# The seams of a linear-attention and mixture-of-experts layer: load order, bias rows on POOL, scatter waits and holding products

## The chip, the cores and the metric

One core of a Trainium2 chip runs the whole program. The time is device microseconds of one launch. Five engines work side by side: TensorE (PE; its weight loads are listed as PEld), VectorE (DVE), ScalarE (ACT), GpSimd (POOL) and SyncE (SP). SP issues nearly all DMAs; POOL issues the indirect ones, in which every row goes to an address of its own. Engines wait for each other by semaphores alone, and each takes its instructions in the order in which they are written.

## What is computed

The input x has 4096 tokens of 256 channels. Cut to what matters:

```
z   = layernorm(x)
q   = z@Wq + bq;  k = z@Wk + bk;  v = z@Wv + bv        # 8 heads of 32
Q,K = elu(q)+1, elu(k)+1
x   = x + (Q @ (K^T v)) / (Q @ sum(K))                 # linear attention
z   = layernorm(x)
p   = softmax(z @ gate_w.T)                            # 8 experts, the best 2, renormalised
x   = x + sum over the two of p_e * (relu(z @ w1_e.T + b1_e) @ w2_e.T + b2_e)
```

The hidden layer of an expert is 1024 wide.

## The kernel before, in words

**Three stages, 8 groups of 512 tokens each in the first two.** Stage 1 normalises a group (`slot1` on DVE), transposes it on PE (`turn1`), copies the transposes out on ACT (`zt_copy`), projects keys and queries (`project`) and adds up K^T z over all groups. The projections end as an exponential on ACT (`k_tile`, `q_chunk`) and a combining step on DVE (`k_fin`, `q_fin`). The bias of the keys enters as a product of a row of ones with three bfloat16 rows (`kbias`), which DVE makes by five dependent steps and three copies.

**Weights beside it.** The 16 expert weights of 1 MiB each are loaded in stage 1 and split into a float16 high half and a float16 low half. ACT squares each one first (`w_square`, to find its size), DVE makes a scale of it, ACT rounds the high half (`round_piece`) and DVE makes the low half (`low_half`). The last three, 13 to 15, are rounded and completed after stage 2. The last two lie in a staging buffer, `stage`.

**Between stages 1 and 2** ACT and DVE copy the sums out, PE turns them (`turn_sums`) and multiplies them with Wv, and both engines copy the result into a block-diagonal matrix (`kv_bd`).

**Stage 2** divides numerators by denominators, adds x, normalises again, finds the two experts of each token and its place among their rows (`slot2` on DVE, `rank` and `logits` on PE), and POOL scatters each group's rows to memory by expert with eight indirect DMAs (`scatter`, line 465), four times 128 tokens for two experts.

**Stage 3** takes the rows back in tiles of one expert: 32 tiles of 256 rows (pairs), then 8 of 128 (singles). SP loads a tile's rows (`load_rows`), ACT and DVE split them into a high and a low half (`split_hi`, `split_lo`), PE transposes both (`turn_rows`), ACT copies them (`zin_copy`), PE runs the first layer in 48 products (`layer1`, line 1317), DVE and ACT make the hidden halves (`hidden`, `hi_part`), PE runs the second layer (`layer2`), and POOL adds the rows to the output. `staged` writes out the first four tiles and loops over the rest: at each number it calls every step with its lag, in the order given. For PE that is layer 1 of the tile before, the transposes of this tile, layer 2 of the tile two before.

The order around the change is written by hand on each engine. Four places matter:

- SP's first thirteen loads stand in one queue: x of group 0, Wk, Wv, bk, bv, Wq, bq, gate, b1, weight 0, x of group 1, weights 1 and 2. ACT and PE wait for all eight parameters at once (`params_in`), and `slot` on ACT squares weight 0 ahead of group 0's `zt_copy`.
- After stage 1, ACT waits for the sums, and rounds halves 11 and 12 only when its copies into `kv_bd` are done. PE waits for `b1_read` before the numerators.
- After stage 2, DVE waits for `all_sent`, which POOL raises behind the last scatter in its instruction stream, and makes three low halves. PE, ACT and DVE each load eight expert numbers into registers first (`expert_of`, line 319).
- `keep_warm` gives PE products whose results nobody reads: 64 at the start, nine of 512 columns before stage 3.

Of the kernel before, what the change touches and what calls it, by code (L numbers as in the profile page):

```python
# [21 lines left out]
ALU = mybir.AluOpType  # L22
# [27 lines left out]
def staged(eng, n, steps, turn=2, alike=None):  # L50
# [29 lines left out]
def attention_moe(nc, x, wq, bq, wk, bk, wv, bv, gate_w, w1, b1, w2, b2, out):  # L80
# [37 lines left out]
    with ExitStack() as ctx:  # L118
# [124 lines left out]
        hx = sb("hx", [P, 4, 2, TS])  # L243
        hhi = sb("hhi", [P, 2, HC, TS], F16)
        hlo = sb("hlo", [P, 2, HC, TS], F16)
        b2_sb = sb("b2_sb", [P, E, C])
        yu = sb("yu", [P, 2, C])
        yv = sb("yv", [P, 2, C])
        y = sb("y", [P, 2, 2, C])

# [17 lines left out]
        all_sent = sem("all_sent")  # L268
# [8 lines left out]
        NPARAM = 8  # L277
# [48 lines left out]
        def _(sp):  # L326
# [5 lines left out]
            sp.dma_start(wkv_sb[:, :, 0], wk).then_inc(params_in, 16)  # L332
            sp.dma_start(wkv_sb[:, :, 1], wv).then_inc(params_in, 16)
            sp.dma_start(bk_sb[:], bk.partition_broadcast(P)).then_inc(params_in, 16)
            sp.dma_start(bv_ext[:, :, 0:D], bv.rearrange("(o h d) -> o h d", o=1, d=D)).then_inc(params_in, 16)
            sp.dma_start(wq_sb[:], wq).then_inc(params_in, 16)
            sp.dma_start(bq_sb[:], bq).then_inc(params_in, 16)
            sp.dma_start(gw_sb[:], gate_w).then_inc(params_in, 16)
            sp.dma_start(b1_sb[:], b1).then_inc(params_in, 16)
            load_w(0)  # L340
            sp.dma_start(xr[:, 1].rearrange("p j c -> p (j c)"), x_v[1]).then_inc(x_in[1], 16)
            load_w(1)
            load_w(2)
# [92 lines left out]
        def _(pool):  # L436
# [18 lines left out]

            def scatter(i, u):
# [37 lines left out]
        def _(act):  # L494
# [37 lines left out]
            def q_chunk(i, u, f):  # L532
                g = 2 * i + u
                if f == 0 and not early(i, 1):
                    act.wait_ge(qt_out[u], 16 * i)
                act.wait_ge(q_psum, CC * g + f + 1)
# [5 lines left out]
            def slot(g):  # L542
# [7 lines left out]
                w_square(ahead[0])  # L550
                if b >= 0:
# [8 lines left out]
                for n in ahead[1:]:  # L560
# [827 lines left out]
```

## Time and profile before

| | |
|---|---|
| median of three runs | 666.14 us (665.0 to 666.33) |
| profiled execution | 666.19 us, its span 664.4 us |
| busy in the span: PE, DVE | 580.9 us (87%), 482.8 us (73%) |
| busy in the span: ACT, POOL | 320.4 us (48%), 185.0 us (28%) |
| mean granted clock of PE | 0.911 of full |
| moved by DMA | 68.98 MB, mean 104 GB/s |

The span runs from the first to the last instruction of the profiled execution; what lies around it is 1.8 us. Stage 1 reaches to about 112 us, stage 2 to about 223, and the first tile of stage 3 is multiplied from 244 us on. A busy PE is not PE at its peak, since it can be busy at half clock: the share of the granted clock stands beside it.

### The profile page before, as it was taken

What the parts mean: (1) busy time and instruction counts of PE and PEld (TensorE: products, weight loads), DVE (VectorE), ACT (ScalarE), POOL (GpSimd) and SP (SyncE); (2) the same over time, 40 slices, a digit from 0 to 9 for tenths busy, and PEclk for the clock granted to TensorE, in tenths of its full rate; (3) what the DMA queues carried; (4) which work ended last, traced back from release to release, by engine and by line L of the source; (5) the groups of instructions that cost most, each with busy time, mean ns of one, the idle gap of its engine ahead of it and who ended that gap; (6) DMA issues with size and microseconds to landing.
All of it is one profiled execution on the core that took longest, in us unless ns stands there. A gap on an engine that the chain in (4) does not pass through costs nothing.

```text
span 664.4 us, 15210 instructions
## 1 busy us (share of the span) xinstructions
PE 580.9 (87%) x4255; PEld 447.8 (67%) x4256; DVE 482.8 (73%) x1301; ACT 320.4 (48%) x569; POOL 185.0 (28%) x154
## 2 busy tenths in 40 slices
PE   4999999586773148999999999999999999999992
PEld 4777777476773026778787777777777777776771
DVE  6699995799988816676777777777767676766671
ACT  2798996344232214454544444444444544444440
POOL 1000000027777810223232313131313232223122
PEclk8999999767665558999999999999999999999998
DMA  8857714548753451232332322332323232223100
GB/s 293 348 193 287 283 65 155 176 155 278 222 201 130 152 172 28 41 50 50 48 56 44 56 45 49 56 46 52 48 49 48 49 47 33 35 34 50 24 3 1
DMA packets 30151, 68.98 MB, mean 104 GB/s; under 512 B 5408, under 2 KB 16544, under 8 KB 27936
## 3 DMA queue, kind: packets, MB, share of 16 engines
q1 hardware_dynamic: 16672, 51.18, 22.7%
q0 software_dynamic: 13440, 17.32, 15.0%
q8 instruction: 19, 0.31, 0.2%
q14 instruction: 20, 0.16, 0.1%
HBM read 41.40 MB, written 28.13 MB: 105 GB/s over the span
## 4 chain that ended last, share of the span: by engine, by line
PE 58%; POOL 3%; DVE 3%; DMA 2%; issue 2%; ACT 1%; SPq 0%; DVEq 0%; POOLq 0%; ACTq 0%
PE ps L1317 28%; PE ps L1333 18%; PE ps L1335 9%; POOL rows_by_expert L465 3%; PE ps L1347 2%; DMA out<-y,meta 1%; ACT zin L625 0%; DVE yv L1065 0%; DVE yu L1062 0%; DMA rin<-rows_by_expert 0%; DMA rows_by_expert<-rows,idx 0%; DVE hx L1077 0%; ACT y L656 0%; POOL out L484 0%; DVE zsplit L1102 0%
## 5 line engine op out<-in xcount | busy, mean ns | idle before, releaser
L1317 PE MATMUL ps<-zin,w_split 128*128 128x256 f16 (+1 forms) x1920 | 206.1, 266 | 4.2 <-ACT zin L625 4.1
L484 POOL DMA_INDIRECT out<-y,meta x72 | 111.8, 1553 | 311.8 <-ACT y L656 298.9
L1317 PEld LDWEIGHTS ps<-zin,w_split 128*128 x1920 | 176.8, 99 | 29.5 <-issue 6.1
L1333 PE MATMUL ps<-w_split,hhi 128*128 x576 | 173.6, 379 | 1.8 <-DVE yv L1065 1.3
L617 ACT ACTIVATE hhi<-hx 128x512 f16<-128x512 f32 (+1 forms) x160 | 93.3, 587 | 126.9 <-DVE hx L1077 126.1
L1077 DVE SCALAR_TENSOR_TENSOR hx<-ps,l_scale,b_scaled 128x512 f32<-128x512 f32 (+1 forms) x160 | 107.6, 692 | 19.5 <-PE ps L1317 10.6
L465 POOL DMA_INDIRECT rows_by_expert<-rows,idx x64 | 70.9, 1108 | 160.8 <-DVE idx L978 141.7
L1335 PE MATMUL ps<-w_split,hlo 128*128 x576 | 115.2, 273 | 0.0
L1084 DVE SCALAR_TENSOR_TENSOR hlo<-hx,hhi 128x512 f16<-128x512 f32 (+1 forms) x160 | 101.3, 633 | 6.9 <-ACT hhi L617 0.3
L1335 PEld LDWEIGHTS ps<-w_split,hlo 128*128 128x128 f16 x576 | 56.3, 98 | 61.1
L656 ACT ACTIVATE y<-yv,meta 128x256 f32<-128x256 f32 x72 | 36.6, 508 | 96.7 <-DVE yv L1065 93.1
L1062 DVE SCALAR_TENSOR_TENSOR yu<-ps,y_scale,b_sb 128x256 f32<-128x256 f32 x72 | 34.5, 480 | 50.8 <-PE ps L1335 50.8
L1102 DVE TENSOR_TENSOR zsplit<-rin,zsplit 128x512 f16<-128x512 f32 (+1 forms) x40 | 25.6, 639 | 58.0 <-ACT zsplit L635 58.0
L1333 PEld LDWEIGHTS ps<-w_split,hhi 128*128 128x128 f16 x576 | 54.9, 98 | 14.2 <-issue 2.3
L625 ACT ACTIVATE zin<-ps 128x1024 f16<-128x1024 f16 (+1 forms) x40 | 36.8, 921 | 2.0 <-PE ps L1347 2.0
L1176 PE MATMUL ps<-wkv_sb,zT 128*128 128x256 f32 x128 | 34.0, 397 | 3.1 <-ACT zT L523 3.1
L1065 DVE SCALAR_TENSOR_TENSOR yv<-ps,y_scale,yu 128x256 f32<-128x256 f32 x72 | 34.8, 484 | 2.6
L1255 PE MATMUL ps<-kv_blockdiag,qt_ring 128*128 128x132 f32 x128 | 28.7, 413 | 7.7 <-DVE x L893 6.6
L1255 PEld LDWEIGHTS ps<-kv_blockdiag,qt_ring 128*128 128x128 f32 x128 | 26.9, 314 | 8.2 <-issue 7.1
L516 ACT ACTIVATE dump<-w_split 128x2048 bf16<-128x2048 f32 x14 | 26.6, 1901 | 9.6 <-DMA w_split<-w 9.6
L1347 PE MATMUL ps<-ident,zsplit 128*128 128x128 f16 x288 | 23.1, 222 | 9.3 <-DVE zsplit L1102 9.3
L598 ACT ACTIVATE zT<-ps 128x1024 f32<-128x1024 f32 x8 | 8.2, 1023 | 47.4 <-PE ps L1156 47.4
(182 smaller groups left out, 637.3 us busy)
## 6 DMA issues: line engine op xcount, KB each, us to landing
w_split<-w SPq DMA_DIRECT2D x14, 1024.0 KB, 8.4
rin<-rows_by_expert SPq DMA_DIRECT2D x32, 272.0 KB, 2.7
x_ring<-x SPq DMA_DIRECT2D x16, 512.0 KB, 4.3
q_transposed<-qt_ring SPq DMA_DIRECT2D x8, 512.0 KB, 3.0
qt_ring<-q_transposed SPq DMA_DIRECT2D x8, 512.0 KB, 5.6
out<-x SPq DMA_DIRECT2D x8, 512.0 KB, 6.6
w_stage<-w SPq DMA_DIRECT2D x2, 1024.0 KB, 7.1
out<-y,meta POOLq DMA_INDIRECT x72, 3.8
```

Of the source, the lines that this page charges most:

```text
L465: g.indirect_dma_start(out=scratch, out_offset=bass.IndirectOffsetOnAxis(ap=idx[:, r, k, j:j + 1], axis=0), in_=rows[:, r, j], in_offset=N ...
L484: g.indirect_dma_start(out=out, out_offset=bass.IndirectOffsetOnAxis(ap=meta[:, u, h, E:E + 1], axis=0), in_=y[:, u % 2, h], in_offset=Non ...
L617: a.activation(hhi[:, u % 2, 2 * k:2 * k + 2, 0:W], hx[:, k, :, 0:W], ACT.Relu).then_inc(hi_done, 1)
L625: a.activation(zin[:, u % 2, :, 0:W], ps[:, 6 + u % 2].bitcast(F16).rearrange("p (c n) -> p c n", n=TS)[:, :, 0:W], ACT.Copy).then_inc(zin ...
L656: a.activation(y[:, u % 2, h], yv[:, h], ACT.Copy, scale=meta[:, u, h].bitcast(F32)[:, dyn(e)]).then_inc(y_done, 1)
L1077: v.scalar_tensor_tensor(hx[:, k, :, 0:W], ps[:, k].rearrange("p (h n) -> p h n", h=2)[:, :, 0:W], l1_scale[:, dyn(e)], b1s[:, dyn(e), 2 * ...
L1084: v.scalar_tensor_tensor(hlo[:, u % 2, 2 * k:2 * k + 2, 0:W], hx[:, k, :, 0:W], 0.0, hhi[:, u % 2, 2 * k:2 * k + 2, 0:W], ALU.max, ALU.sub ...
L1255: ins = t.matmul(ps[:, 4 + j, f * NHC:(f + 1) * NHC], qt[:, u, f, j * P:(j + 1) * P], kv_bd[:, f], start=True, stop=True)
L1317: ins = t.matmul(ps[:, k, h * TS:h * TS + W], w, zin[:, u % 2, zz, 0:W], start=(n == 0), stop=(n == 3 * CC - 1))
L1333: t.matmul(ps[:, 4 + h], hhi[:, u % 2, c, h * P:(h + 1) * P], both, start=(c == 0), stop=False)
L1335: ins = t.matmul(ps[:, 4 + h, C:2 * C], hlo[:, u % 2, c, h * P:(h + 1) * P], high, start=False, stop=(c == HC - 1))
L1347: ins = t.transpose(ps[:, 6 + u % 2].bitcast(F16)[:, c * TS + h * P:c * TS + (h + 1) * P], zsplit[:, u % 2, h, c * P:(c + 1) * P], ident16[:])
```

## The change

**Head.** The order of SP's loads becomes x of group 0, bk, Wk, x of group 1, Wq, bq, weights 0 to 2, b1, gate, bv, Wv. bk, Wk and the two for queries get semaphores of their own, and each user waits for its own; `params_in` counts the other four. POOL makes the three bias rows, with the same five steps and three copies and a memset of `kbias`. In its first slot ACT does `zt_copy` before `w_square`. DVE goes from `slot1(0)` straight to `slot1(1)`.

**Between attention and routing.** ACT rounds half 11 before it waits for the sums, and half 12 between its copies. PE's wait for `b1_read` moves from before the numerators to before the first `turn2`.

**Into the experts.** The last group's scatters count on `last_six` (the first six) and `last_two`. DVE waits until the six have landed, makes the low halves 13 and 14, and half 15 behind tile 0's `split_lo`. PE waits for the six as well, ahead of its eight register loads, and then runs 12 products in place of nine, and three more ahead of tile 1's transposes. At number 1 PE transposes tile 1 before layer 1 of tile 0, and ACT copies those transposes before the hidden halves of tile 0. The first layer waits for 15 low halves, the second for 16. In memory `hlo` now lies where the staged weight 15 was, `hx`, `hhi` and `b2_sb` behind it, with a hole in front; b2's load no longer waits for the low halves.

The diff, without the semaphores' names and what only repeats:

```diff
-def staged(eng, n, steps, turn=2, alike=None):
+def staged(eng, n, steps, turn=2, alike=None, second=None):
...
-        for f, lag in steps:
+        for f, lag in (second if number == 1 and second else steps):
...
             sp.dma_start(xr[:, 0].rearrange("p j c -> p (j c)"), x_v[0]).then_inc(x_in[0], 16)
-            sp.dma_start(wkv_sb[:, :, 0], wk).then_inc(params_in, 16)
+            sp.dma_start(bk_sb[:], bk.partition_broadcast(P)).then_inc(bk_in, 16)
+            sp.dma_start(wkv_sb[:, :, 0], wk).then_inc(wk_in, 16)
+            sp.dma_start(xr[:, 1].rearrange("p j c -> p (j c)"), x_v[1]).then_inc(x_in[1], 16)
+            sp.dma_start(wq_sb[:], wq).then_inc(wq_in, 16)
+            sp.dma_start(bq_sb[:], bq).then_inc(wq_in, 16)
+            for n in range(3):
+                load_w(n)
+            sp.dma_start(b1_sb[:], b1).then_inc(params_in, 16)
...
             for k in range(BACK):
-                sp.wait_ge(scattered[k], SCATTERS * len(range(k, NG, BACK)))
+                sp.wait_ge(scattered[k], SCATTERS * len(range(k, NG - 1, BACK)))
+            sp.wait_ge(last_six, 16 * 6)
+            sp.wait_ge(last_two, 16 * 2)
...
-                    sp.wait_ge(wlo, 2 * NG)
...
+            full, rest1, rest2 = bk_sb[:], kf[:, 0], kf[:, 1]
+            g.memset(kbias[:], 0.0).then_inc(bk_steps, 1)
+            pool.wait_ge(bk_in, 16)
+            g.tensor_scalar(full, full, 1.0, None, ALU.add).then_inc(bk_steps, 1)
+            pool.wait_ge(bk_steps, 2)
+            g.tensor_copy(bk_parts[:, 0], full).then_inc(bk_steps, 1)
+            pool.wait_ge(bk_steps, 3)
+            g.tensor_tensor(rest1, full, bk_parts[:, 0], ALU.subtract).then_inc(bk_steps, 1)
...
+            g.tensor_copy(kbias[64:65], rest2[64:65]).then_inc(kbias_done, 1)
...
-                            in_=rows[:, r, j], in_offset=None).then_inc(scattered[r], 16)
+                            in_=rows[:, r, j], in_offset=None).then_inc(
+                                scattered[r] if n < NG - 1 else last_six if j < 3 else last_two, 16)
...
-            pool.sem_inc(all_sent, 1)
...
-                w_square(ahead[0])
-                if b >= 0:
+                    w_square(ahead[0])
...
-                for n in ahead[1:]:
+                for n in ahead[1:] if b >= 0 else ahead:
                     w_square(n)
...
-            act.wait_ge(params_in, 16 * NPARAM)
             for g in range(NG + 1):
                 slot(g)
+            for n in BATCHES[NG - 1][1:]:
+                round_piece(n)
             act.wait_ge(kv_sum, GT * NG)
             a.activation(m_in[:, 0], ps[:, MBANK[0], 0:C + 1], ACT.Copy).then_inc(m_sb, 1)
             act.wait_ge(mt_psum, 1)
             a.activation(m_turned[:], ps[:, KBANK[0]].rearrange("p (c n) -> p c n", n=C), ACT.Copy).then_inc(mt_sb, 1)
+            for n in BATCHES[NG]:
+                round_piece(n)
             act.wait_ge(kv_all, 2)
...
-            staged(act, NT, [(split_hi, 0), (hi_part, 1), (zin_copy, 0), (meta_copy, 0), (weigh, 2)], turn=RING, alike=PAIRS)
+            staged(act, NT, [(split_hi, 0), (hi_part, 1), (zin_copy, 0), (meta_copy, 0), (weigh, 2)], turn=RING, alike=PAIRS,
+                   second=[(split_hi, 0), (zin_copy, 0), (hi_part, 1), (meta_copy, 0)])
...
             slot1(0, kv_on=False)
+            slot1(1)
             dve.wait_ge(params_in, 16 * NPARAM)
...
-            dve.wait_ge(all_sent, 1)
-            for n in BATCHES[NG + 1]:
+            dve.wait_ge(last_six, 16 * 6)
+            for n in BATCHES[NG + 1][:-1]:
                 low_half(n)
...
+                if early(j, 1):
+                    low_half(NW - 1)
+                    dve.wait_ge(wlo, NW)
...
             pe.wait_ge(tables, 1)
+            pe.wait_ge(last_six, 16 * 6)
             for j in range(PAIRS, NT):
                 expert_of(pe, "pe", j)
-            keep_warm(w1s[:, 0, 0, 0:4].rearrange("p m n -> p (m n)"), 7, 9)
+            warm = w1s[:, 0, 0, 0:4].rearrange("p m n -> p (m n)")
+            keep_warm(warm, 7, 12)
...
-                    pe.wait_ge(wlo, 2 * NG)
+                    pe.wait_ge(wlo, NW - 1)
...
+                if early(j, 2) and j == 1:
+                    keep_warm(warm, 0, 3)
                 pe.wait_ge(zlo, RING * i + u + 1)
...
-            staged(pe, NT, [(layer1, 1), (turn_rows, 0), (layer2, 2)], turn=RING, alike=PAIRS)
+            staged(pe, NT, [(layer1, 1), (turn_rows, 0), (layer2, 2)], turn=RING, alike=PAIRS,
+                   second=[(turn_rows, 0), (layer1, 1)])
```

## Rows read from the trace of the kernel before

**Rows 1.** The chain of waits in order of time: start, us, engine, tile, line.

```profile
233.80 2.44 DMA rows_by_expert<-rows,idx
237.12 2.65 DMA rin<-rows_by_expert
241.30 1.05 PE ps L1347 x8
...
243.65 5.21 PE ps L1317 x24
...
266.81 5.24 PE ps L1317 x48
```

**Rows 2.** Timeline, 0 to 40 us: start, us, engine, line, operation, [idle before <-releaser].

```profile
8.95 1.32 PE L1156 MATMUL ps<-ident,z 128*128 128x128 f32 x8 [0.63 <-DVE z L751]
...
12.91 1.91 ACT L516 ACTIVATE dump<-w_split 128x2048 bf16<-128x2048 f32 x1 [9.62 <-DMA w_split<-w]
...
14.81 1.00 ACT L523 ACTIVATE zT<-ps 128x1024 f32<-128x1024 f32 x1
...
15.87 2.07 PE L1176 MATMUL ps<-wkv_sb,zT 128*128 128x256 f32 x4 [3.09 <-ACT zT L523]
...
17.98 0.47 ACT L530 ACTIVATE kexp<-ps,neg 128x256 f32<-128x256 f32 x1 [2.17 <-PE ps L1176]
...
19.90 0.47 ACT L530 ACTIVATE kexp<-ps,neg 128x256 f32<-128x256 f32 x1 [1.45 <-PE ps L1176]
```

**Rows 3.** Windows of 1 us: busy us of each engine, PEclk, DMA share, GB/s.

```profile
13.00:14.00 1.00, 0.00 (x0) 0.00 (x0) 0.00 (x0) 1.00 (x1) 0.00 (x0) 0.55 1.00 422
...
19.00:20.00 1.00, 1.00 (x4) 0.81 (x3) 0.34 (x2) 0.10 (x1) 0.00 (x0) 0.54 1.07 431
...
255.00:256.00 1.00, 1.00 (x10) 0.77 (x8) 0.62 (x2) 0.00 (x0) 0.00 (x0) 0.72 0.64 139
```

**Rows 4.** Timeline, 104 to 128 us, between attention and routing.

```profile
111.73 0.39 ACT L572 ACTIVATE z<-ps 128x257 f32<-128x257 f32 x1 [1.67 <-PE ps L1184]
...
117.27 2.00 ACT L507 ACTIVATE w_split<-w_split,wsc 128x2048 f16<-128x2048 f32 x1
...
117.34 2.04 PE L1255 MATMUL ps<-kv_blockdiag,qt_ring 128*128 128x132 f32 x16 [0.96 <-DVE gw_centred L862]
...
119.30 2.35 DVE L721 SCALAR_TENSOR_TENSOR w_split<-w_split,wsc 128x2048 f16<-128x2048 f32 x1 [2.82 <-ACT w_split L507]
...
124.07 0.19 DVE L900 TENSOR_SCALAR den<-ps 128x32 f32<-128x32 f32 x1
```

**Rows 5.** Waits of DVE, 124 to 224 us: us in total, times, longest.

```profile
DVE x L893 <- DVE rden L902: 0.5, 1, 0.5
```

**Rows 6.** Timeline, 223 to 262 us, from routing into the experts.

```profile
223.23 2.35 DVE L721 SCALAR_TENSOR_TENSOR w_split<-w_split,wsc 128x2048 f16<-128x2048 f32 x1
223.70 2.72 POOL L465 DMA_INDIRECT rows_by_expert<-rows,idx  x1 [0.30 <-issue]
...
225.69 2.00 ACT L507 ACTIVATE w_split<-w_stage,wsc 128x2048 f16<-128x2048 f32 x1 [7.25 <-issue]
...
228.98 1.96 POOL L465 DMA_INDIRECT rows_by_expert<-rows,idx  x1 [0.30 <-issue]
...
229.31 4.02 PE L1132 MATMUL ps<-w_split,tri 128*128 128x512 f16 x9 [14.09 <-issue]
...
232.53 0.97 POOL L465 DMA_INDIRECT rows_by_expert<-rows,idx  x1 [0.30 <-issue]
...
244.15 0.69 DVE L1102 TENSOR_TENSOR zsplit<-rin,zsplit 128x512 f16<-128x512 f32 x1 [2.90 <-ACT zsplit L635]
...
254.08 7.08 PE L1317 MATMUL ps<-zin,w_split 128*128 128x256 f16 x48 [2.17 <-ACT zin L625]
```

**Rows 7.** Register loads of line 319 by sequencer: duration min/median/max in ns, first and last start.

```profile
L319 PEldq TENSOR_LOAD <-tile_exp x8: 298/335/598, 223.3 to 228.7; - x8
...
L319 ACTq TENSOR_LOAD <-tile_exp x8: 274/284/731, 225.8 to 230.4; - x8
```

More of the change, by code:

```diff
@@ L249, in attention_moe @@
         y = sb("y", [P, 2, 2, C])
+        gap_bytes = 4 * (3 * 2 * C * GT + PIECE) - (4 * (2 * RING * ROW + 32 * RING + 8 * C) + 2 * (8 * C + 4 * CC * TS))
+        hole = sb("hole", [P, gap_bytes // 4])
+        hlo = sb("hlo", [P, 2, HC, TS], F16)
+        hx = sb("hx", [P, 4, 2, TS])
+        hhi = sb("hhi", [P, 2, HC, TS], F16)
+        b2_sb = sb("b2_sb", [P, E, C])
         names = """consts kv_ones pad_out spare_out b2_in
@@ L535, in q_chunk @@
                     act.wait_ge(qt_out[u], 16 * i)
+                if g == 0:
+                    act.wait_ge(wq_in, 32)
                 act.wait_ge(q_psum, CC * g + f + 1)
@@ L578, in _ @@
                              ps[h * D:(h + 1) * D, MBANK[1], h * VW:(h + 1) * VW], ACT.Copy).then_inc(kvbd, 1)
-            for n in BATCHES[NG - 1][1:]:
-                round_piece(n)
-            for n in BATCHES[NG]:
-                round_piece(n)
             def normalise2(i, u):
@@ L802, in slot1 @@
                     dve.wait_ge(rstd1, RSTEPS * (g + 1))
+                    if g == 0:
+                        dve.wait_ge(kv_ones, 3)
                     if g >= 2:
@@ L825, in _ @@
             slot1(0, kv_on=False)
+            slot1(1)
             dve.wait_ge(params_in, 16 * NPARAM)
-            dve.wait_ge(kv_ones, 4)
-            full, rest1, rest2 = (z[:, 1, k, 0:C] for k in range(3))
-            c, _ = chain(bk_steps, 0)
-            c(v.tensor_scalar, full, bk_sb[:], 1.0, None, ALU.add)
-            c(v.tensor_copy, bk_parts[:, 0], full)
-            c(v.tensor_tensor, rest1, full, bk_parts[:, 0], ALU.subtract)
-            c(v.tensor_copy, bk_parts[:, 1], rest1)
-            c(v.tensor_tensor, rest2, rest1, bk_parts[:, 1], ALU.subtract)
-            dve.wait_ge(bk_steps, 5)
-            v.tensor_copy(kbias[0:1], bk_parts[0:1, 0]).then_inc(kbias_done, 1)
-            v.tensor_copy(kbias[32:33], bk_parts[32:33, 1]).then_inc(kbias_done, 1)
-            v.tensor_copy(kbias[64:65], rest2[64:65]).then_inc(kbias_done, 1)
             v.tensor_reduce(b1max[:], b1_sb[:], AX.X, ALU.max, apply_absolute_value=True).then_inc(h_steps, 1)
-            dve.wait_ge(kbias_done, 3)
-            for k in range(1, NG + 1):
+            for k in range(2, NG + 1):
                 slot1(k, norm=k < NG)
@@ L1114, in _ @@
                 expert_of(dve, "dve", j)
-            dve.wait_ge(wlo, 2 * NG)
+            dve.wait_ge(wlo, 2 * NG - 1)
             for k in range(BACK):
-                dve.wait_ge(scattered[k], SCATTERS * len(range(k, NG, BACK)))
+                dve.wait_ge(scattered[k], SCATTERS * len(range(k, NG - 1, BACK)))
+            dve.wait_ge(last_six, 16 * 6)
+            dve.wait_ge(last_two, 16 * 2)
             for u in range(2):
@@ L1162, in project @@
                 g = 2 * i + u
-                if early(g, 1):
-                    pe.wait_ge(params_in, 16 * NPARAM)
+                if early(g, 1) and part == 0:
+                    pe.wait_ge(wk_in, 16)
                     pe.wait_ge(kbias_done, 3)
@@ L1188, in q_chunk @@
                 def q_chunk(f):
-                    if not head:
+                    if head:
+                        pe.wait_ge(wq_in, 32)
+                    else:
                         pe.wait_ge(q_act, 2 * (CC * (g - 1) + f + 1))
@@ L1226, in _ @@
             pe.wait_ge(h_steps, 1)
+            pe.wait_ge(params_in, 16 * NPARAM)
             for c in range(CC):
@@ L1242, in _ @@
                 ins.then_inc(kv_all, 1)
-            pe.wait_ge(b1_read, 2)
             pe.wait_ge(kvbd, CC * HB)
@@ L1259, in turn2 @@
             def turn2(i, u):
+                if 2 * i + u == 0:
+                    pe.wait_ge(b1_read, 2)
                 pe.wait_ge(x2_done, 2 * i + u + 1)
@@ L1324, in layer2 @@
                 e = expert_of(pe, "pe", j)
-                if not early(j, 1):
+                if early(j, 1):
+                    pe.wait_ge(wlo, NW)
+                else:
                     pe.wait_ge(yv_done, granules(j))
```

35 lines of the change are left out of this document (15 added, 20 removed).

## The prediction, made before the change was run

> **What bounds the kernel now.** I read the chain of waits first, in order of time. From 266.8 us to the end it is TensorE alone: one tile of the expert stage after another, a first layer of 48 products in 5.24 us each time [rows 1]. Nothing that the change touches lies there, so the change is worth what it takes off the time at which that train starts to run at full pace. Ahead of it the chain runs through POOL's scatters, their landing (2.44 us from the last start), the first rows' load (2.65 us), the transposes of tile 0, and two first layers that are slower than all later ones: the first starts at 243.65 [rows 1], the second at 254.08, after a stall of 2.2 us, and takes 7.08 [rows 6].
>
> Then I read the timeline at the three seams. At the head PE finishes its first transposes at 10.3 us; ACT sits in the first weight's square, which waited 9.6 us for the load, and only then copies zT, so the first projection starts at 15.87 [rows 2]. The one-microsecond windows show PE at half clock (0.50, 1.2 GHz) from 13.1 to 19.9 us [rows 3]. Between attention and routing DVE waits 2.82 us for ACT's eleventh weight half [rows 4]. The third view is DVE's waits from 124 to 224 us: 0.5 us in all [rows 5], so there DVE's own order sets the time, and an earlier start is passed on whole.
>
> **Part 1, the head.** x0's way through VectorE is untouched, so PE ends its transposes at 10.3 as before. Now ACT has no wait for all parameters and copies zT ahead of the square: 1.0 us, from 10.4 to 11.4 instead of 14.81 to 15.81 [rows 2]. PE projects from 11.45, after a pause of 1.2 us where before it had next to nothing to do for 5.6 and its clock fell at 13.1 [rows 2, 3]; at full clock a projection takes half of 2.07 us. Two are done by 13.6.
>
> The next on the path is ACT: the square of weight 0 (1.91 us) now stands between the zT copy and the first exponential. That weight had 1.42 MiB ahead of it in SP's queue and now has 1.63 (x1 passed to the front, wv and three small ones to the back); it was there at 12.91 [rows 2]. The 0.21 MiB more is 0.5 us at the 422 GB/s of that stretch [rows 3]; three issues fewer ahead of it and the small packets gone work the other way. Bounds: 11.4, when ACT is free, and 13.4; I take 12.5. The exponential then starts at 14.5 instead of 17.98: 3.5 us. The second one, which waited for a slow projection and came 1.92 us after the first [rows 2], follows at once: 1.4 more. From there ACT, PE and DVE run in the old order; later inputs (weight 1, 2.5 us behind weight 0) may take some back. I take 4.5 us, from 2.5 to 5.
>
> What is costed at nothing: the bias rows on POOL. POOL was otherwise idle here; nothing waits for them until 11.45, and ACT cannot use the projection before 14.5, so they may be ready as late as 13.3. The trace has no such operation on POOL; with nothing as the lower bound and a whole scatter of 0.97 us [rows 6] as the upper for each of nine, behind a bias row that lands at about 5 (an estimate: it has 0.5 MiB ahead of it, weight 0 had 1.42 and its own 1 MiB and took 12.9 us), they end between 5 and 13.8. I take 9, near the middle: hidden; at the upper end half a microsecond shows. DVE is rid of the same chain and goes straight to x1's statistics, but its next product waits for the exponential, so that gains nothing more. The moved loads (b1, gate, bv, wv) are wanted about 100 us later. The pad store on SP is still behind all of them and is wanted only after routing; SP issues the same 13 transfers ahead of it.
>
> **Part 2, between attention and routing.** ACT idled 1.67 us before 111.73 [rows 4]; now it rounds half 11 there (2.0 us), so its part of the sums comes 0.4 us late, and with it the turned sums, the block-diagonal copies and PE's numerators: 117.34 becomes 117.7. Half 12 is rounded while PE multiplies. In return the halves are ready when DVE comes from its copies, at 119.30 - 2.82 + 0.4 = 116.9: two low halves of 2.35 us start there instead of at 119.30, and its attention step at 124.07 moves to 121.8 [rows 4]. The numerators (2.04 us) end at 119.7 and stay hidden. Gain 2.3 us; bounds 1.0 and the whole 2.82. What could be late next is group 1's q, reloaded behind the last store; DVE has all of group 0's attention step, statistics and roots before it needs them, and the lower bound allows for the rest. The wait for b1_read, moved behind the numerators, costs nothing: DVE's copy for it stays ahead of the low halves.
>
> **Part 3, into the experts.** Before, the three low halves (from 223.23) lie on the third to fifth of the last eight scatters, 223.70 to 228.98, which take 2.72, 1.95 and 1.96 us where one takes 0.97 with 0.30 between [rows 6]. Now they wait. All times here are before's, with the gain of parts 1 and 2 left off. Free of them the sixth scatter starts at 223.70 + 3 x 1.27 = 227.5 and lands 2.44 later [rows 1], at 229.95; the eighth starts at 230.05 and lands at 232.5 instead of 236.2. The rows of tile 0 come at 232.5 + 0.9 + 2.65 = 236.0 instead of 239.8.
>
> But I don't book these 3.7 us. ACT's rounding of half 15 waits for low half 13 (230.0 + 2.35), and behind it stand ACT's eight register loads, before from 225.8 to past 230.4, some 5 us [rows 7]: ACT is free at 237.6, and tile 0 is split 1.5 us later (from the rows' landing at 239.77 to 241.30 before [rows 1]), at 239.1. And PE's wait for six stands ahead of its own eight loads: 223.3 to 229.3, 6.0 us, where they hid behind the scatters [rows 6, 7]. Then come 12 products instead of nine: nine took 4.02 us at half clock [rows 6], so 12 take 5.4, or 4.9 if the clock rises after 4 us of work, as it did from 15.87 to 19.9 [rows 2, 3]. PE gets to tile 0's transposes at 229.95 + 6.0 + 4.9 = 240.9. So PE's own queue ends last: 240.9 instead of 241.30.
>
> Next, tile 1's transposes go ahead of the first layer of tile 0. From the start of tile 0's to the end of tile 1's low split took 3.54 us (241.30 to 244.15 + 0.69) [rows 1, 6]; with transposes at full clock 3.1. Low half 15 fits inside that on DVE. Then 0.6 for tile 1's transposes: the first layer starts at 244.6, one microsecond *later* than before. Then both first layers run without the stall of 2.2 us between them and at full clock, 5.4 us each (5.24 and the last product's end): the second ends at 255.4 instead of 254.08 + 7.08 = 261.16 [rows 6]. That is 5.8 us. Against it stand some 2 us in which PE idles after its three products; the stall of 2.2 us before 254.08 was followed by a fall of the clock at 255.4 [rows 3, 6] and 1.7 us (7.08 - 5.4). A coin's chance of that, and ready times on PE up to half a microsecond later, leave 4.6; bounds 2.5 and 6.
>
> The new places in memory remove b2's wait for the low halves, which were done anyway: nothing. The other waits only change names.
>
> **Sum.** 4.5 + 2.3 + 4.6 = 11.4 us off the profiled execution's 666.19 us (span 664.4 and 1.8 around it, which stays): 654.8. The median of the runs is 666.14, the same for this purpose.
>
> **Rivals.**
> 1. Weights arrive too late at the head. For: the loads took 422 GB/s there with the engines fully busy [rows 3]. Against: only half a microsecond of bytes is added. Weight 0 at 13.4 or weight 1 behind it makes the gain 2.5: 656.8. Chance 0.13.
> 2. The long scatters are not the low halves' doing. For: only that other scatters in this stage are long too. Against: three follow each other just while three low halves run. Without that gain the sixth lands at 233.7, all of part 3 is 3.7 later and worth 0.9: 658.5. Chance 0.12.
> The Trainium skill (SBUF — State Buffer, "Who interferes with whom") says that a VectorE operation with two SBUF inputs blocks only a GpSimd instruction that reads SBUF, and infers that it leaves descriptor writing alone; by that the scatters would not have stretched, and this rival would hold. The rows speak against it: two-input low halves, 1.96 to 2.72 us instead of 0.97 [rows 6].
> 3. The start is earlier but swallowed in routing, by loads or by POOL: 16 scatters at 1.27 us stand behind the last index but one. Then only part 3 counts: 661.6. Against: DVE has 0.5 us of waits in 100 [rows 5]. Chance 0.05.
> 4. Slower. The tiles of the hidden layer and b2 lie at other addresses, and all 40 tiles (32 pairs, 8 singles) use them. If that or the changed code costs each tile 0.29 us, the gain is gone; at 0.5 us it is 20 us, and 674.8. For: it is the only thing that multiplies by 40. Against: PE's products set the pace there [rows 1], and their operands in the weights stay put. Chance 0.07, nearly all of it beyond what can be measured.
> The forecast has 0.60; 0.03 is left for a better one than all bounds.
>
> **Numbers.** Bounds of the parts added: 6 to 13.8 us off, 652.4 to 660.2. With rivals 1 and 2 inside, the range is 652 to 661, and leaves out rivals 3 and 4 and some of the tails. A measurement of this kernel tells 0.2% (1.3 us). Faster 0.91, same 0.03, slower 0.06.
>
> **What would show it.** Part 1: the zT copy at 10.4, the first exponential at 14 to 15, full clock through 12 to 20 us, POOL's last bias row before 13.3. Part 2: no wait of DVE before its eleventh low half, and an attention step 6 to 7 us earlier than 124.07. Part 3: all last scatters at 0.97 us; PE's products 6 us behind the sixth landing; a first layer that starts about a microsecond late by the old count, and no gap behind it. Wrong would be: the first weight later than 13.4, the clock at half through both first layers, or a tile spacing in the expert stage that differs from before.

## The result and the profile after

The changed kernel takes 654.97 us (median of four runs, 652.66 to 656.31) beside 666.2 us for the kernel before. The ratio is 0.983, with a 95% interval of 0.980 to 0.986. Five more runs of it gave 653.46 us and again 0.983 (0.981 to 0.985). The prediction was 654.8 us, and the range 652 to 661.

The profiled execution is the fastest of the first four: 652.66 us, span 650.9 us, PE busy 576.5 us (89%), mean granted clock 0.925 in place of 0.911. So its trace gained 13.5 us where the median gained 11.2. What parts the two is mostly the clock ahead of the experts, a term that the prediction had at 1.7 us; the repeat of the run below shows what it is worth.

**Head** (answers [rows 2, 3]). The timeline of the changed kernel, and the same two one-microsecond windows (busy us of PE, PEld, DVE, ACT, POOL; then PEclk, DMA share, GB/s):

```profile
5.34 0.87 POOL L465 TENSOR_SCALAR bk_sb<-bk_sb 128x256 f32<-128x256 f32 x1 [1.97 <-DMA bk_sb<-bk]
...
6.76 0.67 POOL L469 TENSOR_TENSOR kf<-bk_sb,bk_parts 128x256 f32<-128x256 f32 x1
6.94 0.51 DVE L703 TENSOR_TENSOR newton<-rstd,ve 128x4 f32<-128x4 f32 x1
...
9.67 1.52 DVE L774 TENSOR_SCALAR z<-x_ring,mean_var,rstd 128x256 f32<-128x256 f32 x4
...
11.72 1.02 ACT L546 ACTIVATE zT<-ps 128x1024 f32<-128x1024 f32 x1 [8.42 <-PE ps L1173]
12.64 1.90 ACT L539 ACTIVATE dump<-w_split 128x2048 bf16<-128x2048 f32 x1
...
14.53 0.88 ACT L553 ACTIVATE kexp<-ps,neg 128x256 f32<-128x256 f32 x2
...
21.13 3.64 PE L1201 MATMUL ps<-z,kf 128*128 128x257 f32 x16
```

```profile
13.00:14.00 1.00, 1.00 (x6) 0.81 (x6) 0.01 (x1) 1.00 (x1) 0.00 (x0) 1.00 1.01 426
19.00:20.00 1.00, 1.00 (x4) 0.49 (x3) 1.00 (x5) 1.00 (x2) 0.00 (x0) 1.00 1.03 430
```

The copy of zT no longer waits behind a square, both first exponentials run back to back from 14.53 (17.98 and 19.90 before), and the clock is full where it was at half. POOL's last bias row ends at 10.07. The first product of K^T z starts at 21.13, before at 26.19: 5.06 us. Two lines of before, for z and for that product:

```profile
8.39 1.38 DVE L751 TENSOR_SCALAR z<-x_ring,mean_var,rstd 128x256 f32<-128x256 f32 x4
...
26.19 3.64 PE L1184 MATMUL ps<-z,kf 128*128 128x257 f32 x16
```

One thing is worse: z of the first group starts at 9.67, before at 8.39. DVE's small steps, 0.16 us each before, take up to 0.52 us as long as POOL makes bias rows.

**Between attention and routing** (answers [rows 4]):

```profile
106.78 0.39 ACT L597 ACTIVATE z<-ps 128x257 f32<-128x257 f32 x1
107.72 0.33 SPq L389 DMA_DIRECT2D q_transposed<-qt_ring  x1
...
111.34 2.34 DVE L744 SCALAR_TENSOR_TENSOR w_split<-w_split,wsc 128x2048 f16<-128x2048 f32 x1
...
116.10 0.19 DVE L912 TENSOR_SCALAR den<-ps 128x32 f32<-128x32 f32 x1
...
117.05 0.33 SPq L378 DMA_DIRECT2D qt_ring<-q_transposed  x1
...
120.60 3.89 PE L1274 MATMUL ps<-kv_blockdiag,qt_ring 128*128 128x132 f32 x16 [4.64 <-DMA qt_ring<-q_transposed]
...
124.60 0.19 DVE L912 TENSOR_SCALAR den<-ps 128x32 f32<-128x32 f32 x1 [0.67 <-PE ps L1274]
```

DVE's low half 11 has no wait any more, and the first division moves from 124.07 to 116.10, 8.0 us. But the numerators of group 1 wait 4.64 us for their q: it was stored at 107.72 and its reload could be issued only at 117.05, 9.3 us later. DVE's waits from 124 us on, 0.5 us in all before [rows 5], now have another entry ahead of the scatters, beside the 0.67 us of the row above:

```profile
DVE wts L703 <- ACT wts L625: 1.2, 1, 1.2
```

**Into the experts** (answers [rows 1, 6, 7]). First the timeline, then pieces of the chain (start, us, what) and PE's register loads (duration min/median/max in ns, first and last start us):

```profile
223.39 2.39 DVE L744 SCALAR_TENSOR_TENSOR w_split<-w_split,wsc 128x2048 f16<-128x2048 f32 x1 [6.09 <-DMA rows_by_expert<-rows,idx]
223.46 0.96 POOL L488 DMA_INDIRECT rows_by_expert<-rows,idx  x1 [0.30 <-issue]
...
231.86 2.35 DVE L744 SCALAR_TENSOR_TENSOR w_split<-w_stage,wsc,w_split 128x2048 f16<-128x2048 f32 x1
233.04 0.61 PE L1375 MATMUL ps<-ident,zsplit 128*128 128x128 f16 x8
...
248.10 0.59 PE L1359 MATMUL ps<-w_split,hhi 128*128 x2
```

```profile
220.93 2.43 DMA rows_by_expert<-rows,idx
223.37 5.69 issue
229.05 4.15 PE ps L1149 x12
...
237.16 10.65 PE ps L1341 x96
```

```profile
L324 PEldq TENSOR_LOAD <-tile_exp x8: 298/304/648, 223.5 to 228.4; - x8
```

All last scatters take 0.96 to 0.99 us. Behind the sixth landing (223.37) the chain runs through PE's own queue: 5.69 us of register loads, then 12 products. The first layers of both tiles run as one block of 96 products in 10.65 us, without a stall. The second layer starts at 248.10, before at 261.44:

```profile
261.44 0.60 PE L1333 MATMUL ps<-w_split,hhi 128*128 x2
```

From there the tile spacing is 10.88 us as before.

### The profile page after: what moved, and what is told of

It is laid out like the page before. It is cut to its first block, busy times and chain, and to the rows that moved or that the text cites. A ratio compares the mean times of both kernels' runs of the same rounds, so it can differ in the third digit from the quotient of the medians.

```text
span 650.9 us, 15228 instructions
## 1 busy us (share of the span) xinstructions
PE 576.5 (89%) x4261; PEld 446.1 (69%) x4262; DVE 481.2 (74%) x1292; ACT 319.9 (49%) x569; POOL 184.9 (28%) x163
## 4 chain that ended last, share of the span: by engine, by line
PE 59%; issue 3%; DVE 2%; DMA 2%; POOL 2%; ACT 1%; DVEq 0%; POOLq 0%; ACTq 0%
PE ps L1341 28%; PE ps L1359 18%; PE ps L1361 9%; PE ps L1375 2%; POOL rows_by_expert L488 2%; DMA out<-y,meta 2%; PE ps L1149 1%; DVE yv L1077 1%; DVE yu L1074 1%; ACT zin L648 0%; ACT y L679 0%; DMA rows_by_expert<-rows,idx 0%; POOL out L507 0%; DVE zsplit L1114 0%; DVE wts L703 0%
## 5 line engine op out<-in xcount | busy, mean ns | idle before, releaser
L1341 PE MATMUL ps<-zin,w_split 128*128 128x256 f16 (+1 forms) x1920 | 201.7, 262 | 1.0 <-ACT zin L648 0.4
L1341 PEld LDWEIGHTS ps<-zin,w_split 128*128 x1920 | 174.9, 98 | 23.7 <-issue 2.5
L488 POOL DMA_INDIRECT rows_by_expert<-rows,idx x64 | 65.8, 1029 | 148.5 <-ACT rows L613 127.6
L1274 PE MATMUL ps<-kv_blockdiag,qt_ring 128*128 128x132 f32 x128 | 30.3, 429 | 6.9 <-DMA qt_ring<-q_transposed 4.6
L1193 PE MATMUL ps<-wkv_sb,zT 128*128 128x256 f32 x128 | 32.1, 380 | 1.0 <-ACT zT L546 1.0
L1211 PE MATMUL ps<-zT,wq_sb 128*128 128x512 f32 x64 | 30.1, 592 | 0.0
L1201 PE MATMUL ps<-z,kf 128*128 128x257 f32 x128 | 29.1, 380 | 0.0
```

What stands on the lines that cost most here:

```text
L488: g.indirect_dma_start(out=scratch, out_offset=bass.IndirectOffsetOnAxis(ap=idx[:, r, k, j:j + 1], axis=0), in_=rows[:, r, j], in_offset=N ...
L1274: ins = t.matmul(ps[:, 4 + j, f * NHC:(f + 1) * NHC], qt[:, u, f, j * P:(j + 1) * P], kv_bd[:, f], start=True, stop=True)
L1341: ins = t.matmul(ps[:, k, h * TS:h * TS + W], w, zin[:, u % 2, zz, 0:W], start=(n == 0), stop=(n == 3 * CC - 1))
```

## The experiments

Twelve runs follow, eleven other kernels and the changed one again, in four groups, each beside the kernel before. "Before" was 665.0 us for the first eight, 664.4 for the next three, 664.9 for the last. Where a difference is under 2 us I compare ratios, and say so where the intervals overlap.

| run | median us (fastest, slowest) | ratio to before, interval |
|---|---|---|
| part 1 alone | 659.41 (658.42, 660.16) | 0.992 (0.990 to 0.994) |
| part 2 alone | 663.57 (659.72, 664.93) | 0.999 (0.998 to 1.000) |
| part 3 alone | 660.30 (659.87, 662.07) | 0.994 (0.992 to 0.996) |
| changed, one bias row | 652.65 (651.70, 654.05) | 0.981 (0.979 to 0.983) |
| changed, q before weight 15 | 651.42 (651.01, 654.05) | 0.981 (0.979 to 0.984) |
| changed, old order | 653.54 (653.01, 655.99) | 0.983 (0.981 to 0.984) |
| changed, no products | 653.77 (652.30, 653.92) | 0.983 (0.982 to 0.985) |
| changed, low halves at once | 655.58 (653.78, 656.43) | 0.985 (0.983 to 0.987) |
| changed, again | 653.46 (652.62, 655.25) | 0.983 (0.981 to 0.985) |
| changed, loads first | 653.23 (653.02, 654.47) | 0.983 (0.981 to 0.984) |
| early start | 650.53 (649.26, 652.23) | 0.979 (0.977 to 0.981) |
| early start, held clock | 648.35 (648.16, 650.27) | 0.977 (0.974 to 0.979) |

**One part at a time.** Each takes the kernel before and that part's edits alone.

> The kernel before with part 1 alone (load order, bias rows on POOL, the copy of zT ahead of the first square). Theory: the head gains the 5.1 us that the changed kernel's trace shows (first group's sums 26.19 before, 21.13 after) and routing passes it on, less 0.3 to 0.5 us for group 1's q, whose reload comes out late: 661.3 to 661.6. Rival, the gain is swallowed in routing by loads: 663 or more.

Measured: 5.6 us below before, by the interval 4.3 to 6.9. The 4.6 to 4.9 that were expected (against the 666.2 us of the first runs) lie inside it. The rival falls: from the copy of the sums to the third group's division it took 30.91 us, before 30.92.

> The kernel before with part 2 alone (ACT rounds halves 11 and 12 early, b1_read later). Theory: DVE's first attention step comes 2.9 us earlier, but group 1's q is reloaded no earlier than before, so that 1.2 to 1.6 us are left: 664.6 to 665.0. Rival, the prediction's own term, all of it passed on: 663.3 to 663.9.

Measured: 1.4 us, as expected, with an interval that reaches no change and leaves out the rival's 2.3. Its single profile is its fastest run, 3.9 us under the median, so its absolute times are not used: in this execution the old head was itself faster, with weight 0's square at 10.95 in place of 12.91, no fall of the clock, and the sums copied at 107.90 in place of 111.73. Why the weight came early is open. From the copy of the sums to the third group's division it took 29.89 us, before 30.92.

> The kernel before with part 3 alone (wait for six, 12 and 3 products, order of the second tile, places in memory). Theory: 4.6 us by the prediction's term, up to 7.1 as in the one trace of the changed kernel where the clock rose early: 659 to 661.6, and with the two above it sums to the whole (11.2 us by the medians). Rival, the parts depend on each other: the three sum to less than 9 or more than 14.

Measured: 4.7 us. The three gains add up to 11.7, the whole change gains 11.2: within the noise of the three, the parts hardly touch each other.

**What POOL's bias rows cost.** The one-row form leaves out the two low bias rows.

```diff
-            g.tensor_scalar(full, full, 1.0, None, ALU.add).then_inc(bk_steps, 1)
...
+            g.tensor_scalar(kbias[0:1], bk_sb[0:1], 1.0, None, ALU.add).then_inc(kbias_done, 1)
```

> The changed kernel, in which POOL makes one bias row in one step instead of three rows in eight; left out are the two rows that hold the rounding of the key bias. Theory: POOL's steps slow VectorE's small steps on x0 (normalised at 9.67 instead of 8.39 us), and the copy of zT sets the start; without them it starts at 10.4 instead of 11.72, and the time falls by 0.5 to 1.3 us, to 653.7 to 654.5. Rival, weight 0 is just there at 12.6 and sets the start anyway: the first exponential stays at 14.4 to 14.6, no difference.

Measured: 12.4 us below before, where the changed kernel's first four runs are 11.2 below; the intervals overlap, but the trace shows where the rest comes from. Its timeline:

```profile
5.28 0.87 POOL L465 TENSOR_SCALAR kbias<-bk_sb 1x256 bf16<-1x256 f32 x1 [1.90 <-DMA bk_sb<-bk]
...
6.72 0.16 DVE L691 TENSOR_TENSOR newton<-rstd,ve 128x4 f32<-128x4 f32 x1
...
8.48 1.38 DVE L762 TENSOR_SCALAR z<-x_ring,mean_var,rstd 128x256 f32<-128x256 f32 x4
...
10.39 1.02 ACT L534 ACTIVATE zT<-ps 128x1024 f32<-128x1024 f32 x1 [7.09 <-PE ps L1161]
...
14.14 0.82 ACT L541 ACTIVATE kexp<-ps,neg 128x256 f32<-128x256 f32 x2
...
19.81 3.64 PE L1189 MATMUL ps<-z,kf 128*128 128x257 f32 x16
```

With POOL silent behind 6.2 us, DVE's small steps take 0.16 us again, and zT is copied at 10.39, where the prediction had put it. The sums are copied at 105.46 in place of 106.78. The exponential gains only 0.4 us, since weight 0's square waits for its load until 12.23. Yet K^T z starts 1.3 us earlier, 9.42 us behind the copy of zT, as in the changed kernel (9.41): what sets that start is the copy, not the exponential.

In the changed kernel the step at 6.94 ended at 7.45, just behind POOL's step from 6.76 to 7.43, and the one of 0.52 us at 8.16 ended 0.02 us behind POOL's step from 7.99 to 8.66: both lasted until the POOL step beside them was done. By the Trainium skill (SBUF — State Buffer, "Who interferes with whom") a VectorE operation with two inputs in SBUF contends with a GpSimd instruction that reads SBUF, over a port pair that it calls an exclusive lock. These two steps agree.

**The reload of q.**

```diff
                     load_q(0, 0)
-                    load_w(NW - 1)
...
                     load_q(i, u)
+                if 2 * i + u == 1:
+                    load_w(NW - 1)
```

> The changed kernel, with the load of weight 15 (1 MiB) moved on SP from ahead of the last store of q to behind the reload of group 1's q. Theory: of part 2's 2.9 us 1.8 were lost because that store landed 9.3 us after its issue and group 1's numerators waited 4.6 us for q; without the weight in front they start at about 117 instead of 120.6 in the trace, the third attention step comes 1.5 to 1.9 us earlier, and the time falls from 11.2 us below the kernel before to 12.5 to 13. Rival, TensorE at half clock in routing sets the second step anyway: at most 0.7 us.

Measured: 13.6 us below before, more than expected; the interval still overlaps the changed kernel's, and the trace decides. Its timeline:

```profile
107.48 0.32 SPq L388 DMA_DIRECT2D q_transposed<-qt_ring  x1
...
112.01 0.32 SPq L378 DMA_DIRECT2D qt_ring<-q_transposed  x1
...
117.17 3.86 PE L1275 MATMUL ps<-kv_blockdiag,qt_ring 128*128 128x132 f32 x16 [1.29 <-DVE x L906]
```

The reload is issued 4.5 us behind the store, not 9.3, and no numerator waits for it. From the copy of the sums to the third division: 28.06 us, before 30.92, in the changed kernel 29.75. So the store had stood behind weight 15's 1 MiB, and in this trace part 2 gains 2.9 us once it does not. Three of the five runs lie at 651.0 to 651.4, two at 653.6 and 654.1; what parts runs of one kernel so far is looked at in the repeat below.

**The old order of the first tiles** (without the `second` lists and the three products ahead of tile 1's transposes).

> The changed kernel with the old order of the second tile (first layer of tile 0, then transposes of tile 1) and without the three products there. Theory: the first layer starts 2.3 us earlier, but the stall of 2.2 us behind it is back, and the clock may fall in it: 0 to 2 us slower than the changed kernel. Rival, the order is the main part of part 3: 3 us slower or more.

Measured: no slower than the changed kernel, so the rival falls. In its timeline (of its slowest run, 655.99 us) the stall is back, and so is the fall of the clock behind it:

```profile
235.73 5.41 PE L1340 MATMUL ps<-zin,w_split 128*128 128x256 f16 x48 [1.31 <-ACT zin L648]
...
243.75 6.42 PE L1340 MATMUL ps<-zin,w_split 128*128 128x256 f16 x42 [2.17 <-ACT zin L648]
```

But its first layer starts earlier, 44.85 us behind the last group's division; in the two profiles of the changed kernel that is 45.54 and 47.19. The new order moves a pause of PE from behind the first layer to ahead of it.

**No holding products** (neither the 12 nor the three).

> The changed kernel without its 12 and 3 holding products. Theory: the transposes of tile 0 start a microsecond earlier, but TensorE comes to the first layers at half clock and stays so for 4 to 5 us of them: 1 to 2.5 us slower than the changed kernel. Rival, the products only lengthen TensorE's queue: the same or up to 1 us faster.

Measured: the same as the changed kernel; the rival holds. The timeline of its fastest run:

```profile
231.24 1.04 PE L1372 MATMUL ps<-ident,zsplit 128*128 128x128 f16 x8 [23.01 <-DVE zsplit L1114]
...
235.78 11.51 PE L1340 MATMUL ps<-zin,w_split 128*128 128x256 f16 x96
```

Without products PE takes tile 0's transposes the moment they are ready, and starts the first layers 13.2 us behind the sixth landing (222.62), where the changed kernel's first profile took 13.8 (237.16 and 223.37); it then pays for the cold clock with 0.9 us (11.51 and 10.65). Products that start this late cost about what they give back.

**Low halves at once** (DVE does not wait for the six scatters).

```diff
-            dve.wait_ge(last_six, 16 * 6)
```

> The changed kernel, in which VectorE doesn't wait for the six scatters before low halves 13 and 14 (TensorE still does). Theory: two low halves lie on scatters again and stretch two of them by 1 to 1.8 us each, so that the sixth lands, and everything behind it starts, 2 to 3 us later: 1.5 to 3 us slower. Rival 2 of the prediction, long scatters have another cause: no difference.

Measured: 1.3 us slower by the ratios, 1.7 above the median of the changed kernel's nine runs (653.9); the intervals overlap, the trace decides. The sixth scatter lands 33.8 us behind the last group's division, in both profiles of the changed kernel 31.75:

```profile
216.71 2.35 DVE L744 SCALAR_TENSOR_TENSOR w_split<-w_split,wsc 128x2048 f16<-128x2048 f32 x1
217.88 2.02 POOL L488 DMA_INDIRECT rows_by_expert<-rows,idx  x1 [0.30 <-issue]
218.97 2.34 DVE L741 SCALAR_TENSOR_TENSOR w_split<-w_stage,wsc,w_split 128x2048 f16<-128x2048 f32 x1
...
220.19 1.96 POOL L488 DMA_INDIRECT rows_by_expert<-rows,idx  x1 [0.30 <-issue]
```

The two scatters that start while a low half runs take 2.02 and 1.96 us, all others of the last eight 0.96. So the stretched scatters of [rows 6] were the low halves' doing, and rival 2 of the prediction falls. Not every overlap costs that: in the changed kernel the eighth scatter starts 0.07 us behind a low half (223.46 and 223.39, above) and takes 0.96 us; why is open. The inference of the Trainium skill that is weighed there (same page and section), that a two-input VectorE operation leaves descriptor writing alone, does not hold for this operation: here the measurement decides.

**The changed kernel once more.**

> The changed kernel itself once more, to stand beside the next two. Its four runs so far lie between 652.66 and 656.31 us, median 654.97, and the fastest of them is the profiled one. If the differences between its runs come from where TensorE's clock rises and falls around the first two first-layer groups, a new profile with another time than 652.66 shows them at another length than 10.65 us: about 12 us where the run is 2 us longer. If its scatter comes from elsewhere, they take 10.65 us again at whatever time. Median expected: 654 to 655.5 us.

Measured: 653.46 us; the profiled run is its slowest, 655.25. Its timeline and two windows (columns as above):

```profile
228.36 5.30 PE L1149 MATMUL ps<-w_split,tri 128*128 128x512 f16 x12 [20.23 <-issue]
233.45 1.01 PE L1375 MATMUL ps<-ident,zsplit 128*128 128x128 f16 x8
...
237.97 12.16 PE L1341 MATMUL ps<-zin,w_split 128*128 128x256 f16 x96 [0.27 <-issue]
```

```profile
233.00:234.00 1.00, 1.00 (x8) 0.70 (x7) 0.35 (x1) 0.00 (x0) 0.00 (x0) 0.50 0.65 241
...
239.00:240.00 1.00, 1.00 (x7) 0.74 (x5) 0.00 (x0) 0.00 (x0) 0.00 (x0) 0.50 0.00 0
```

The same instructions in the same order, but the clock rose later (at the end of tile 0's transposes, not within the 12 products) and fell again as the first layers began. Products 1.15 us longer, transposes 0.40, first layers 1.51: 3.1 us. The two runs differ by 2.6, since the repeat is ahead until there (its sixth scatter landed at 222.53, not at 223.37). So these two runs are parted by where the clock rises and falls between 228 and 242 us. In other profiles the block of 96 products took 10.65 or 10.66 us (part 3 alone, q before weight 15, and the held clock below), and 11.5 to 12.3 us in the rest that keep the order.

**Register loads first** (PE's eight, ahead of its wait for six).

> The changed kernel with TensorE's eight register loads ahead of its wait for six scatters. My theory: the 5.7 us of loads between the sixth landing (223.37) and the products (229.05) are on the path, and with them PE's own queue ends last. Without them the products run at 223.4 to 227.8, and tile 0's transposes wait for its low half, at 231.95 instead of 233.04: the first layers start 1.1 us earlier. But then PE idles 4 us between the products and the transposes; if its clock falls there, the transposes and the first 20 products at half clock give 1 us back. Median: 0 to 1.1 us below the changed kernel of this call. Rival, the loads are hidden anyway because the rows of tile 0 and ScalarE's own loads end at the same time: 0, and the start of the first layers stays within 0.3 us of 237.16 - 223.37 = 13.8 us behind the sixth landing.

Measured: 0.2 us below the repeat in the same call, which does not separate the theories. The trace does: the first layers start 12.74 us behind the sixth landing, so the rival falls. But PE then idles 3.28 us and 1.59 us around tile 0's transposes, and the first layers run partly at half clock, 12.32 us. This profile also lost the whole gain of part 2, whose code it shares: the reload of group 1's q was issued 10.0 us behind its store, and from the copy of the sums to the third division it took 31.04 us.

**An early start, and then one with a held clock.** Beside what the expectations say, the edits are these; the last three belong to the second of the two kernels.

```diff
+                if early(j, 1):
+                    split_hi(0, 1)
...
-                if early(j, 1):
+                if early(j, 2) and j == 1:
                     low_half(NW - 1)
...
-            keep_warm(warm, 7, 12)
+            keep_warm(warm, 7, 28)
...
+                if early(j, 2) and j == 1:
+                    keep_warm(warm, 0, 3)
...
+                if early(i, 1) and u == RING - 1:
+                    sp.dma_start(b2_sb[:].rearrange("p e c -> p (e c)"), b2.partition_broadcast(P)).then_inc(b2_in, 16)
```

> An attempt at a better kernel: the changed one with weight 15's load behind the reload of group 1's q, the register loads of PE, ACT and DVE all ahead of their waits, tile 1's high half made straight behind tile 0's on ACT, low half 15 behind tile 1's low half instead of tile 0's, 22 products in place of 12, and none ahead of tile 1's transposes. My theory: what ends last in the changed kernel after the scatters is queues (register loads, the low half between the two tiles' halves), not data. Tile 0's rows land 4.1 us behind the sixth scatter's landing... its high half, 0.63, its low half, 0.69, then tile 1's two, 1.4, its transposes 0.6 and the copy 1.0: the first layers start 9.5 to 11 us behind the sixth landing, where they start 13.8 to 14.2 behind it now. With the q reload's gain of 2 to 3.5 us, that is 5 to 7 us below the changed kernel of this call: 647 to 650 us. Rival, the second tile's rows land later than ScalarE can take them and the high half of tile 1 then holds up tile 0's copy: the start comes 12 us or more behind the sixth landing, and the median is 650 to 652. Rival, the clock falls after the 22 products: first layers of 11.5 to 12.1 us instead of 10.65, 1 to 1.5 us more.

Measured: 650.53 us, 2.9 below the repeat: half a microsecond short of the expected times and well short of 5 to 7. The first layers start 11.3 us behind the sixth landing, between the 9.5 to 11 of the theory and the first rival's 12. The theory's "queues, not data" failed: tile 0's high half, which waits for the rows, starts 6.8 us behind that landing (229.24 and 222.44), not 4.1, and tile 1's waits 1.57 us for its rows. The second rival came true:

```profile
222.49 6.45 PE L1153 MATMUL ps<-w_split,tri 128*128 128x512 f16 x22 [14.44 <-DMA rows_by_expert<-rows,idx]
...
231.43 0.63 ACT L663 ACTIVATE zsplit<-rin 128x512 f16<-128x512 f32 x1 [1.57 <-DMA rin<-rows_by_expert]
...
232.85 1.03 PE L1377 MATMUL ps<-ident,zsplit 128*128 128x128 f16 x8 [1.48 <-DVE zsplit L1121]
...
233.72 11.68 PE L1345 MATMUL ps<-zin,w_split 128*128 128x256 f16 x96
```

> The early start, with 28 products ahead of tile 0's transposes in place of 22, three more ahead of tile 1's, and b2's 1 MiB loaded behind the first four tiles' rows instead of behind the first two. In the early start the clock fell at 232.7, after two pauses of PE of 1.8 and 1.5 us, so tile 1's transposes took 1.03 us and the first layers 11.68 instead of 10.65; and tile 1's rows landed 3.87 us after their issue at 227.54, beside b2's load, where a load of rows takes 2.65 us at the least. My theory: the products fill both pauses and hold the clock, 1.4 us, and the rows of tile 1 come up to 1.2 us earlier, of which the products let through about half. Median 1 to 2 us below the early start's ratio of 0.9787, that is a ratio of 0.976 to 0.977. Rival one: the clock falls or not by a phase that the products don't set, as it did in two runs of the changed kernel with the same products; then the median stays at 0.978 to 0.980 and the profile may show either length. Rival two: the rows are slowed by each other and by the scatters' last writes, not by b2; then tile 1's rows land at the same 3.9 us.

Measured: 648.35 us, ratio 0.977 as expected, the fastest kernel of all, by the ratios about 4 us below the changed kernel. It differs from the early start in the products and in b2's load at once; only the trace can part the two:

```profile
229.25 0.63 ACT L664 ACTIVATE zsplit<-rin 128x512 f16<-128x512 f32 x1 [0.81 <-DMA rin<-rows_by_expert]
...
230.22 0.61 PE L1380 MATMUL ps<-ident,zsplit 128*128 128x128 f16 x8
...
232.15 10.65 PE L1346 MATMUL ps<-zin,w_split 128*128 128x256 f16 x96 [0.22 <-ACT zin L654]
```

The clock held through the transposes and both first layers, and tile 1's rows came earlier with b2 out of the way: their high half starts 4.3 us behind the first load's issue (224.97), in the early start 5.0 (226.41). In this profile, of its fastest run, rivals one and two both fail; the interval still overlaps the early start's. PE's 28 products now end last (9.01 us in the chain, the clock rising late in them), so a few fewer might do better; that was not run.

## Why the prediction came out right, and where it did not

**Part 1: 4.5 predicted, 5.6 by the experiment, 5.06 in the trace.** The clock is full as argued, weights did not come late, and the square (12.64; 12.5 predicted) and the exponential (14.53; 14.5) stand where they were put. Two steps failed all the same.

The first is "x0's way through VectorE is untouched": the bias rows, costed at nothing because POOL was idle, cost 1.2 us at z and 1.3 at the copy of zT and at the sums. I asked only when they would be ready, 10.07 us and well before 13.3, and not whom they would slow.

The second is "the next on the path is ACT". In all eleven profiles of kernels with the new head K^T z starts 9.41 or 9.42 us behind the copy of zT, also in the one-row run, where the exponential comes 3.75 us behind that copy and not 2.81. In the changed kernel PE is busy in every window of 1 us from 13 us to that start: it is PE's own work that ends last, not the exponential. So the gain is 3.1 us of the copy (14.81 to 11.72) and 2.0 us of the clock (the same stretch took 11.38 us before, and 9.39 in the profile of part 2 alone, where the old head kept its clock), not the 3.5 and 1.4 less 0.4 of the sum. That the sum came near is luck, and so is the square's 12.64: it began when the late copy let ACT go, while weight 0 was there by 12.23 in the one-row run.

**Part 2: 2.3 predicted, 1.2 kept in the first profile.** This term is mis-sized. The seam itself gave 3.0 us, but group 1's q came late and took 1.9 of it back. Five more profiles with the same loads kept 1.6 to 1.9 us, and the one with the register loads first kept nothing. The prediction named that reload as what could be late next, and then argued that DVE had enough to do before it needed it. What it left out is that the store behind which the reload waits shares the queue with weight 15. It also counted group 0's numerators at 2.04 us; the clock fell there (0.72 from 112 to 113 us, then 0.50), they took 3.73 us and ended 0.14 us before their division.

**Part 3: 4.6 predicted, 4.7 by the experiment.** The scatters came back to 0.96 us, PE's own queue ended last, the stall is gone. From the last group's division to the first second layer it took 63.64 us before, 56.48 in the first profile and 59.64 in the repeat's: a gain of 7.2 or 4.0, and the clock is what parts them. The prediction had put a coin's chance on a fall of the clock, at 1.7 us; it is worth 3.1. It had the first layers start a microsecond later than before; behind the last division they start 0.3 us earlier in the first profile and 1.3 later in the repeat's. And one reason was not what carries the gain: with the old order, and with no products at all, the kernel is as fast. Of the 4.7 us a single edit accounts for 1.3 to 1.7, the low halves that wait. How the rest divides among edits that can stand in for each other was not settled: no run left out the order and all products together.

**The rivals.** Weights late (1): the one-row run squares weight 0 at 12.23 us, the moment it lands, and the sums did not wait for it. Scatters long anyway (2): falls by the low halves at once. Swallowed in routing (3): from the third group's division to the eighth's it took 55.15 us before and 55.09 after, so the gain went through whole. Slower by tile (4): the spacing is 10.88 us in both.

So the total is close partly by luck. Up to the copy of the sums, from there to the third division and into the experts the first profile gained 5.0, 1.2 and 7.2 us, the repeat's 5.3, 1.7 and 4.0, where 4.5, 2.3 and 4.6 were predicted: the misses have opposite signs, and the median lies between the two.

## What to carry to other kernels

Before work is moved to an idle engine, look at what its neighbour does beside it, not only at when it will be done. A forecast that meets its times can still have the path wrong: vary one candidate (here the copy against the exponential) and see which of them the next stage follows. When a seam is shortened, follow the next data through its queue, store and reload with everything that stands ahead of them. Products that hold the clock did not pay here where they started late; the clock held in the one profile in which they filled PE's idle time up to the work. Register loads that stand between a landing and the work can go ahead of the wait: that brought the first layers 1.0 us nearer to the landing than in the first profile, though by itself it made no measurable difference to the time.

## What the hardware showed that I had not expected

- POOL's simple steps on 128x256 elements took 0.40 to 0.87 us, and DVE's two-input steps of 0.16 us beside them took up to 0.52 us.
- A reload that waits for a 512 KB store was issued 9.3 us behind it with a 1 MiB load in between (10.0 in another profile), 4.5 us without.
- Two indirect scatters that started 1.2 us after a two-input VectorE step of 2.35 us took 2.02 and 1.96 us in place of 0.96; one that started 0.07 us after such a step took 0.96.
- The granted clock rose 2.9 us after the first of the 12 products in one profile of this kernel and only behind all of them, more than 5 us later, in another; with its fall that is 3.1 us of a 654 us kernel.
